# Edge network of a graph kernel: gather indices converted by GpSimd from whole records, edge values kept in the work table

### What is the reference?

```python
row, col = (edge_idx[0], edge_idx[1])          # src, dst
edge_in = jnp.concatenate([x[row], x[col], edge_features], axis=-1)
h = jax.nn.silu(edge_in @ eW1 + eb1)
edge_feat = jax.nn.silu(h @ eW2 + eb2)
agg = jax.ops.segment_sum(edge_feat, row, num_segments=x.shape[0])
node_in = jnp.concatenate([x, agg], axis=-1)
out = jax.nn.silu(node_in @ nW1 + nb1) @ nW2 + nb2
```

### What does the change do?

The conversion of the indices leaves VectorE. In front of each gather GpSimd now copies the next tile's whole record, 16 floats for each partition, into a tile of integers, as it does in the score stage, and the gather takes its index from column `C_DST` of it. There are 832 copies instead of 208, each one tile ahead, and the semaphore instruction `s_turn` comes once for each gather instead of once for each group. VectorE starts two groups ahead instead of three. The index tile grows from 16 to 256 integers for each partition; the edge values `ef` get no tile of their own and lie in the part of `c.work` behind the attributes.

```diff
--- before.py
+++ after.py
@@ -1631,11 +1631,11 @@
         ohf = sb("ed_ohf", [P, RING, G, P], F32)
         oht = sb("ed_oht", [P, RING, G, P], BF16)
         att = sb("ed_attr_t", [P, 2, P], BF16)
-        idx = sb("ed_idx", [P, RING, G], I32)
+        idx = sb("ed_idx", [P, RING, G, R], I32)
         bg = sb("ed_bg", [P, RING, G * F], F32)
         attr = sb("ed_attrs", [P, RING, P], BF16)
         ht = sb("ed_hts", [P, 2, GP], F32)
-        ef = sb("ed_efs", [P, 2, G, F], F32)
+        ef = c.work[:, NT * 3:NT * 3 + 2 * GP].rearrange("p (b k f) -> p b k f", b=2, k=G)
         pst = t.enter_context(nc.psum_tensor("ps_ed_oht", [P, 1024], BF16))
         psz = [t.enter_context(nc.psum_tensor(f"ps_z{b}", [P, 512], F32)) for b in range(2)]
         pso = [t.enter_context(nc.psum_tensor(f"ps_ed_o{b}", [P, 512], F32)) for b in range(2)]
@@ -1658,22 +1658,28 @@
                 pool.wait_ge(s_ones, 1)
                 pool.memset(attr[:, :, K:K + 3], 1.0).then_inc(s_pad, 1)
 
+                def index(g, r, k):
+                    if k == 0:
+                        wait_count(pool, s_b[r], (g - r) * (16 * G // RING))
+                    pool.tensor_copy(idx[:, r, k, :], c.rec[:, bass.ds(g * G + k, 1), :].rearrange("p t r -> p (t r)")
+                                     ).then_inc(s_idx, 1)
+
                 def gather(g, r):
-                    pool.wait_ge(s_idx, g + 1)
                     wait_count(pool, s_z, g - RING + 1)
-                    pool.sem_inc(s_turn, 1)
                     for k in range(G):
+                        ahead, slot, there = (g, r, True) if k + 1 < G else group_at(g, r, 1, NG)
+                        if there:
+                            index(ahead, slot, (k + 1) % G)
+                        pool.wait_ge(s_idx, G * g + k + 1)
+                        pool.sem_inc(s_turn, 1)
                         pool.indirect_dma_start(bg[:, r, k * F:(k + 1) * F], None, c.b_dram[:, :],
-                                                bass.IndirectOffsetOnAxis(ap=idx[:, r, k:k + 1], axis=0)
+                                                bass.IndirectOffsetOnAxis(ap=idx[:, r, k, C_DST:C_DST + 1], axis=0)
                                                 ).then_inc(s_b[r], 16)
+                index(0, 0, 0)
                 each_group(pool, gather)
 
             @block.vector
             def _(dve):
-                def index(g, r):
-                    wait_count(dve, s_b[r], (g - r) * (16 * G // RING))
-                    dve.tensor_copy(idx[:, r, :], c.rec[:, bass.ds(g * G, G), C_DST]).then_inc(s_idx, 1)
-
                 def front(g, r):
                     dve.wait_ge(s_lr[r // 2], ring_count(g, r, 16))
                     wait_count(dve, s_z, g - RING + 1)
@@ -1700,7 +1706,7 @@
                         dve.tensor_tensor(acc, acc, pss[r % 2][:, k * P:(k + 1) * P], ALU.add).then_inc(s_add, 1)
 
                 def step(g, r):
-                    for by, work in ((3, index), (2, front), (0, by_edges), (-3, back)):
+                    for by, work in ((2, front), (0, by_edges), (-3, back)):
                         at, slot, there = group_at(g, r, by)
                         if there:
                             work(at, slot)
@@ -1723,7 +1729,7 @@
                     dve.wait_ge(s_bias, n)
                     dve.scalar_tensor_tensor(out=b2k[:, :], in0=b2p[:, j, :], scalar=c.ident[:, j:j + 1],
                                              in1=b2k[:, :], op0=ALU.mult, op1=ALU.add).then_inc(s_bias, 1)
-                each_group(dve, step, lead=3, lag=3, rings=2)
+                each_group(dve, step, lead=2, lag=3, rings=2)
 
             @block.scalar
             def _(act):
```

### What did one profiled run look like?

One profiled execution on the slowest core, in us unless ns is written; L12 is line 12 of the kernel. 1 busy time (PEld: TensorE's weight loads), 2 busy tenths in 40 slices (PEclk: granted clock), 3 DMA queues, 4 the chain that ended last, 5 costly groups with the idle time before them and its releaser, 6 DMA issues. The chain is left out here.

```text
span 5858.2 us, 84864 instructions
## 1 busy us (share of the span) xinstructions
PE 2949.5 (50%) x21791; PEld 2632.7 (45%) x21792; DVE 2392.3 (41%) x6263; ACT 771.5 (13%) x1649; POOL 4124.3 (70%) x5000
## 2 busy tenths in 40 slices
PE   6444444442233233221666566666635676676666
PEld 5333333331233222221665555555534666666665
DVE  7555555551233233248333333333344333333335
ACT  0111011010000000001111111111122222222222
POOL 0688888886888888851888888888854666666562
PEclk9756566565556566555777888877767888888888
DMA  2200000002222222210444444444452222222222
GB/s 82 100 11 11 11 11 11 11 11 91 66 68 70 65 69 69 65 44 5 35 35 35 35 35 35 35 35 35 35 132 77 61 63 63 61 63 61 62 61 73
DMA packets 301448, 293.45 MB, mean 50 GB/s; under 512 B 62976, under 2 KB 240570, under 8 KB 300377
## 3 DMA queue, kind: packets, MB, share of 16 engines
q0 software_dynamic: 201376, 176.66, 19.1%
q1 hardware_dynamic: 97144, 103.12, 6.1%
q10 hardware_dynamic: 2880, 13.11, 0.5%
HBM read 198.74 MB, written 93.92 MB: 50 GB/s over the span
## 5 line engine op out<-in xcount | busy, mean ns | idle before, releaser
L1087 POOL DMA_INDIRECT sums_dram<-we_merged_rows,we_idx x832 | 1289.5, 1550 | 423.8 <-issue 197.8
L1666 POOL DMA_INDIRECT ed_bg<-b_rows_dram,ed_idx x832 | 812.3, 976 | 513.4 <-issue 267.5
L796 POOL DMA_INDIRECT sc_k<-k_rows_dram,sc_idx x832 | 820.2, 986 | 186.9 <-issue 150.4
L642 POOL DMA_INDIRECT records_dram<-rec_out,row_idx x784 | 776.8, 991 | 205.9 <-issue 104.5
L880 PE MATMUL ps_q<-tab,sc_oht 128*128 x1664 | 358.3, 402 | 818.8 <-DVE sc_oht L809 431.8
L880 PEld LDWEIGHTS ps_q<-tab,sc_oht 128*128 128x128 f32 x1664 | 332.7, 306 | 852.7 <-issue 852.7
L1238 PE MATMUL ps_merged<-we_rows,we_same_dst 128*128 128x129 f32 x1664 | 337.2, 365 | 582.4 <-issue 438.1
L1238 PEld LDWEIGHTS ps_merged<-we_rows,we_same_dst 128*128 128x128 f32 x1664 | 287.8, 260 | 618.4 <-issue 609.0
L1700 DVE TENSOR_TENSOR vals<-vals,ps_ed_s 128x128 f32 x832 | 238.8, 287 | 798.8 <-remote 355.6
L824 DVE TENSOR_TENSOR sc_prods<-ps_q,sc_k 128x1024 f32<-128x1024 f32 x104 | 127.3, 1224 | 845.4 <-remote 473.9
L1140 DVE SCALAR_TENSOR_TENSOR we_firsts<-we_merged_rows,lane_unmark,two_marks 128x4 f32<-128x4 f32 x208 | 46.2, 222 | 1017.0 <-ACT we_merged_rows L1183 1017.0
(11 more groups left out here) (300 smaller groups left out, 6369.6 us busy)
## 6 DMA issues: line engine op xcount, KB each, us to landing
sc_lane_rows<-lanes_dram SPq DMA_DIRECT2D x104, 256.0 KB
ed_lane_rows<-lanes_dram SPq DMA_DIRECT2D x104, 256.0 KB
sc_k<-k_rows_dram,sc_idx POOLq DMA_INDIRECT x832
sums_dram<-we_merged_rows,we_idx POOLq DMA_INDIRECT x832
ed_bg<-b_rows_dram,ed_idx POOLq DMA_INDIRECT x832
sums_dram<-zero_rows ACTq DMA_DIRECT2D x20, 640.0 KB, 9.7
records_dram<-rec_out,row_idx POOLq DMA_INDIRECT x784
mi_rows<-sums_dram SPq DMA_DIRECT2D x48, 256.0 KB, 4.4
```

The costliest lines, as they stand in the source:

```text
L642: pool.indirect_dma_start(c.rec_rows, bass.IndirectOffsetOnAxis(ap=idx[:, b, j:j + 1], axis=0), out[:, b, j, :], None, bounds_check=SLOTS ...
L796: pool.indirect_dma_start(kg[:, r, k * F:(k + 1) * F], None, c.k_dram[:, :], bass.IndirectOffsetOnAxis(ap=idx[:, r, k, C_DST:C_DST + 1], a ...
L1087: pool.indirect_dma_start(c.acc_dram[k][:, :], bass.IndirectOffsetOnAxis(ap=idx[:, r, k:k + 1], axis=0), rows[:, r, k, 0:F], None, compute ...
L1666: pool.indirect_dma_start(bg[:, r, k * F:(k + 1) * F], None, c.b_dram[:, :], bass.IndirectOffsetOnAxis(ap=idx[:, r, k:k + 1], axis=0)).the ...
```

### What were the times without the change?

| | |
|---|---|
| median of 3 runs | 5868.12 us |
| lowest and highest | 5862.14, 5869.65 us |
| profiled execution, time | 5859.95 us |
| profiled execution, span | 5858.2 us |
| granted TensorE clock, mean | 0.714 of full speed |
| busy: TensorE, VectorE, ScalarE, GpSimd | 2949.5, 2392.3, 771.5, 4124.3 us |

### What did the forecast say?

The prediction took the other engines, not GpSimd's gathers, to set the edge network's pace, with no engine busy throughout. It summed -10 us for VectorE's relief and 0 for GpSimd's copies to 5858 us, range 5815 to 5910.

### Faster or slower?

Change in run time: -0.14%.

| | before | after |
|---|---|---|
| median of 32 runs | 5868.58 us | 5861.2 us |
| ratio, 95% interval | | 0.9986 (0.9981 to 0.9992) |
| profiled execution, span | 5858.2 us | 5862.0 us |

The changed kernel is 0.14% faster, 7.4 us by the medians. The two profiled executions lie the other way round (5859.95 us, one of the faster ones of before, and 5863.73 us, one of the slower ones of after), so differences of a few microseconds between the two traces prove nothing by themselves.

What follows compares the result with a forecast made beforehand.

Steps and rivals of the forecast that it cites:

- The predicted size, -10 us to 5858 us: Whole kernel: -10 us for VectorE plus 0 for GpSimd, 5858 us, range 5815 to 5910; chance of faster 0.41.
- VectorE's relief: Edge network: 208 conversions leave VectorE, 35.9 us plus 32.2 us idle in front; about 10 of these 68 us reach the end.
- no difference: Whole kernel: the outcome within 0.2% of the time before, given a chance of 0.26.
- The copies cost 0 at the end: Edge network, GpSimd: 832 added copies hide in 173.2 us of remote pauses and 51.4 us of waits for TensorE; 0 counted.
- the term under it: GpSimd: copy and gather 1.33 us as in the score stage, against 1.25 here; 0.08 us each, 67 us over 832.
- The slack that took it up: Edge network, GpSimd: 173.2 us of remote pauses and 51.4 us of waits for TensorE, in which the copies can hide.
- GpSimd's gathers follow the other engines; they do not set the pace: Edge network: matrix work waits only 7.1 us for gathered rows, so GpSimd, 372 us busy in 600, does not set the pace.

### Why the time hardly changed, and why the prediction was right by its numbers and wrong in its picture

**The main cause.** The change puts 209.5 us more work on GpSimd (188.0 us of copies, 21.5 us of longer gathers) and the time did not rise (ratio 0.9986), since GpSimd gave back 76.5 us of gaps, 21.3 us of waits for VectorE's index and 110.3 us of pauses in which it waited with a full ring for matmuls, 208.1 us together. These pauses belong to a stage that neither GpSimd nor TensorE fills: a group of four tiles takes 6.36 us, GpSimd needs 4 x 1.25 = 5.0 us of it for gathers alone (4 x 1.34 = 5.4 with the copies), and TensorE is busy for about 4.3 us of it at a granted clock of 0.84. At the full clock TensorE needs 3.4 us, as shown when three of four gathers were left out: the whole kernel then fell from 5876 to 5246 us with all its matmuls kept, TensorE busy 500 of 500 us. What fills the rest is stoppage. While GpSimd issues gathers one behind the other, the engines that wait for TensorE often get nothing for 5 to 8 us (a SiLU whose product had ended at 4995.5 us started at 5004.1), and they go on after GpSimd's ring is full and it has stopped. ScalarE's first SiLU started 3.3 us after its product's end on average, and 0.06 us after it with one gather for each group. The copies lengthen each gather's turn and shorten the stops.

**The predicted size, -10 us to 5858 us, against -7 us to 5861 us:** right, inside the range, and in part by luck: the 10 us were credited to VectorE's relief, which no run shows, and the start of the stage was left out. By the bound of 0.2% the outcome was "no difference", which the prediction had given 0.26, less than the 0.41 for faster.

**"VectorE's relief brings about 10 of its 68 us":** the direction of the whole was right, but this source is not shown. With VectorE's conversions put back into the changed kernel the ratio to the kernel before was 0.9997 (0.9988 to 1.0006) against 0.9986 (0.9981 to 0.9992): 6 us, intervals overlapping. And the loop did not get shorter in the traces: 1318.5 us from the first to the last matmul with a gathered row before, 1325.8 us after, in single executions.

**What the prediction left out:** the start. The first gather used to wait for an index that VectorE made only behind a clearing of 5.29 us and the bias rows. GpSimd's own copy lets it go 1.7 instead of 9.9 us after the stage begins, and the first matmul with a gathered row comes 5.1 us sooner. That would be most of the 7 us if the loop behind it took as long as before, which the two traces do not show. Moving only these first conversions forward in the kernel before gave 0.9990 (0.9977 to 1.0004) of its time, and holding back the first gather of the changed kernel 1.0011 (0.9998 to 1.0025). Both are in the right direction. The first is not clear of noise; the second is, against the 0.9986 (0.9981 to 0.9992) that the changed kernel had beside its own kernel before, but its 15 us are three times what the start can explain. Whether the start is the whole gain, with relief and copies cancelling, stays open.

**"The copies cost 0 at the end":** right in effect, with the term under it mis-sized. The prediction took 0.96 + 0.21 + 0.15 = 1.33 us for a copy and a gather where the sum is 1.32, so 0.08 us a gather and 67 us where its rows give 0.07 and 58 us. The stream of gathers grew by 209.5 - 76.5 = 133 us, 0.16 us a gather: two undisturbed gathers with a copy between them do stand 1.34 us apart, but after each stop a copy comes first and then 0.56 us until its gather, and the gathers themselves took 1002 instead of 976 ns. The slack that took it up was counted well: 224.6 us of pauses before, of which 110.3 us went. It is not all usable: one more copy for each group, 47.8 us of busy time, cost 18 us. And it is given back: with one copy for each group instead of four, the copies fell by 136 us, the pauses rose by 164 us, and the time stayed at 0.9997.

**"GpSimd's gathers follow the other engines; they do not set the pace":** this step was wrong. It was read from two true rows, that the matmuls wait only 7 us for a gathered row and that GpSimd waits 225 us for others. With two of three table products and three of four second-layer products left out, TensorE's busy share fell from 68% to 57%, and the gathers in 1000 us rose only from 631 to 650. On the chip of that run a kernel with all its matmuls made 617, so 5% more were made, and of about 150 us taken off TensorE's busy time 71 us showed. So TensorE's work has a part in the pace. With three quarters of the gathers left out the kernel fell by 10.7%. So the gathers have the larger part, though no wait names them: they act on when TensorE's results are seen, and the wait is then booked on TensorE or as remote.

**What stays open:** by what path a row of gathers holds TensorE back. The 256 KB loads of the lane rows are not it: shrunk to 128 numbers for each of 8 partitions they left the ratio at 0.9985 and the pauses at 98.8 against 94.6 us. Nor is it the whole volume of the transfers, since the DMA engines' busy share was 0.23 with a quarter of the gathers and 0.24 with all. How many gathers may follow one another before TensorE stops, and whether it is the issuing or the transfers and small packets of the gathers, whose own share fell from 16.4% to 7.3%, wasn't tried. Nor was the move of the edge values alone, or VectorE's start one group later. With the gathers left out three of four tiles had zeros as their rows, and whether that bears on the granted clock wasn't tried either.

### What carries over to other kernels?

Where no engine is full in a stage and its engines pause together, a small change on one of them tells nothing of the limit; leave much of one suspect's work out before pricing anything else, and see how much of its time really went (here three quarters of the gathers: -10.7%; a sixth of TensorE's busy time: -1.2%). Work moved onto an engine that waits with a full ring may cost nothing, but only up to a part of its waits, and taking it off again brings nothing either. And look at the prologue: whoever makes the first index decides when the stage begins.

### What did the runs show of the hardware that was not expected?

A row of GpSimd gathers of 128 rows of 512 B, one each 1.25 us, goes with TensorE making its way through 4 tiles in 6.36 us; with one gather for each 4 tiles it does them in 3.37 us, and its granted clock is then 1.00 instead of 0.84. The SiLU that needs TensorE's product started 3.3 us after the product's recorded end on average with the rows of four, and 0.06 us after it with one gather. A wait called remote, common to three engines, was in each looked-at case a wait for a TensorE result that by its record had been ready for some microseconds.
